# Expert rows added in the output itself, its first 128 rows made last from stored expert rows

### What is the reference?

```python
logits = xf @ w_router.T                       # xf: layernorm of x, 2048 x 512
probs = softmax(logits)
scores, idx = top_k(probs, 2)                  # two experts for each token
scores = scores / sum(scores)
out = 0
for e in range(8):                             # 512 -> 352 -> 512
    y = silu(xf @ w1[e].T) * (xf @ w3[e].T) @ w2[e].T
    out = out + cw[:, e:e + 1] * y             # cw: the token's score for e, else 0
x = x + out
```

### What was edited?

The scatters accumulate into the output itself, which holds x beforehand, and sum_rows and its copies are gone. The output's first 128 rows serve as the place to which empty slots add; slots of the first 128 tokens add there too. The x rows of the first 128 tokens are stored elsewhere (x2_first_rows). ScalarE stores every finished expert tile yo to device memory (slot_rows). At the end GpSimd gathers, from there, the two expert rows of each of the first 128 tokens; VectorE adds them to the x rows, and one DMA writes the output's first 128 rows. The places of the scatter (dest) are worked out on VectorE in steps of their own, behind the indices of the gathers (idx).

```diff
@@ -169,8 +169,8 @@
         idx = at("idx", [P, SLOT_COLS], 204, I32)
         tok = at("tok", [P, TILES], 204.25)
         iota8 = at("iota8", [P, NX], 204.3125)
-        dummy = at("dummy", [P, 1], 200.53125)
         padm = at("padm", [P, SLOT_COLS], 201)
+        token = at("token", [P, SLOT_COLS], 201.4375)
         destf = at("destf", [P, SLOT_COLS], 201.25)
         dest = at("dest", [P, SLOT_COLS], 207.25, I32)
         iota16 = at("iota16", [P, TILES], 204.34375)
@@ -204,6 +204,8 @@
 
         NG = 4
         xg = at("xg", [P, NG, E], 0)
+        x2_first = at("x2_first", [P, E], 36)
+        yg = at("yg", [P, TOPK, E], 38)
         xgTh = at("xgTh", [P, 2, EC, P], 8, F32R)
         xgTl = at("xgTl", [P, 2, EC, P], 12, F32R)
         act = at("act", [P, 2, F], 16)
@@ -217,12 +219,14 @@
         h3_d = nc.dram_tensor("h3_rows", [B * S, E], F32, kind="Internal").ap()
         split_d = nc.dram_tensor("split_weights", [P, NX, 2, 2, EC * F], F32, kind="Internal").ap()
 
-        sum_d = nc.dram_tensor("sum_rows", [B * S + P, E], F32, kind="Internal").ap()
+        y_d = nc.dram_tensor("slot_rows", [SLOT_TILES * P, E], F32, kind="Internal").ap()
+        x2_first_d = nc.dram_tensor("x2_first_rows", [P, E], F32, kind="Internal").ap()
 
         x_t = x.rearrange("b (t p) e -> p (b t) e", p=P)
         out_rows = out.rearrange("b s e -> (b s) e")
         h3_t = h3_d.rearrange("(t p) e -> p t e", p=P)
-        sum_t = sum_d.rearrange("(t p) e -> p t e", p=P)
+        out_t = out_rows.rearrange("(t p) e -> p t e", p=P)
+        y_t = y_d.rearrange("(j p) e -> p j e", p=P)
 
 
         x_in0, x_in1, x_in = sem("x_in0"), sem("x_in1"), sem("x_in")
@@ -271,6 +275,9 @@
         guT_full, guT_ready = sem("guT_full"), sem("guT_ready")
         down_full, yo_ready = sem("down_full"), sem("yo_ready")
         x2_stored, added, sent = sem("x2_stored"), sem("added"), sem("sent")
+        y_stored = [sem(f"y_stored{r}") for r in range(4)]
+        scol_ready, first_in, first_sum = sem("scol_ready"), sem("first_in"), sem("first_sum")
+        x2_first_in = sem("x2_first_in")
         dcol_ready, hot_g_ready = sem("dcol_ready"), sem("hot_g_ready")
         gates_full, gates_ready = sem("gates_full"), sem("gates_ready")
         block = ctx.enter_context(nc.Block())
@@ -418,24 +425,24 @@
             for t in range(TILES):
                 sp.wait_ge(ln3["out"], t + 1)
                 sp.dma_start(h3_t[:, t, :], h3[:, t % NH, :]).then_inc(h3_stored[t % NH], 16)
-                sp.dma_start(sum_t[:, t, :], X[:, t, :]).then_inc(x2_stored, 16)
+                sp.dma_start(out_t[:, t, :] if t else x2_first_d, X[:, t, :]).then_inc(x2_stored, 16)
                 if t % 3 == 2:
                     load_piece(0, t // 3)
             for e in range(1, NW):
                 load_expert(e)
 
-            sp.wait_ge(idx_ready, 1)
+            sp.wait_ge(gates_ready, 1)
+            sp.dma_start(x2_first[:, :], x2_first_d).then_inc(x2_first_in, 16)
             for e in range(NW, NX):
                 before = sp.value_load(cum_i[0:1, e - NW:e - NW + 1], min_val=0, max_val=SLOT_TILES)
                 sp.wait_ge(yo_ready, before + 1)
                 load_expert(e)
 
             sp.wait_ge(added, 16 * SLOT_TILES)
-            COPIES = 4
-            for n in range(COPIES):
-                rows = slice(B * S // COPIES * n, B * S // COPIES * (n + 1))
-                sp.dma_start(out_rows[rows, :], sum_d[rows, :]).then_inc(sent, 16)
-            sp.wait_ge(sent, 16 * COPIES)
+            sp.wait_ge(first_sum, TOPK)
+            sp.dma_start(out_t[:, 0, :], x2_first[:, :]).then_inc(sent, 16)
+            sp.wait_ge(x2_stored, 16 * TILES)
+            sp.wait_ge(sent, 16)
 
 
         @block.gpsimd
@@ -585,7 +592,7 @@
                     pool.wait_ge(added, 16 * j)
                 carry()
                 pool.indirect_dma_start(
-                    out=sum_d[:, :], out_offset=bass.IndirectOffsetOnAxis(ap=dcol[:, r:r + 1], axis=0),
+                    out=out_rows[:, :], out_offset=bass.IndirectOffsetOnAxis(ap=dcol[:, r:r + 1], axis=0),
                     in_=yo[:, r, :], in_offset=None, compute_op=ALU.add,
                 ).then_inc(added, 16)
 
@@ -603,6 +610,18 @@
                 if j + LAG < SLOT_TILES:
                     gather(j + LAG, (j + LAG) % 4, True)
                 scatter(j, j % 4)
+
+            for r in range(4):
+                pool.wait_ge(y_stored[r], 16 * ((SLOT_TILES - 1 - r) // 4 + 1))
+            for k in range(TOPK):
+                pool.tensor_copy(gcol[:, k:k + 1], slot[:, k, 0:1]).then_inc(scol_ready, 1)
+            pool.wait_ge(scol_ready, TOPK)
+            carry()
+            for k in range(TOPK):
+                pool.indirect_dma_start(
+                    out=yg[:, k, :], out_offset=None, in_=y_d[:, :],
+                    in_offset=bass.IndirectOffsetOnAxis(ap=gcol[:, k:k + 1], axis=0),
+                ).then_inc(first_in, 16)
 
 
         @block.scalar
@@ -760,12 +779,19 @@
                 act_e.wait_ge(down_full, j + 1)
                 if free:
                     act_e.wait_ge(added, 16 * (j - 3))
+                    act_e.wait_ge(y_stored[r], 4 * (j - r))
                 act_e.activation(yo[:, r, :], ps[:, 4 + r % 2, :], ACT.Copy,
                                  scale=gslot[:, bass.ds(j, 1)]).then_inc(yo_ready, 1)
+
+            def keep(j, r):
+                act_e.wait_ge(yo_ready, j + 2)
+                act_e.dma_start(y_t[:, bass.ds(j, 1), :], yo[:, r, :].unsqueeze(1)).then_inc(y_stored[r], 16)
 
             rows_T(0, 0, False)
             for j in range(4):
                 silu(j, j, j >= 2)
+                if j >= 2:
+                    keep(j - 2, j - 2)
                 rows_T(j + 1, (j + 1) % 4, j + 1 >= 2)
                 if j == 1:
                     act_e.wait_ge(gates_ready, 1)
@@ -774,14 +800,18 @@
             with act_e.Fori(1, ROUNDS) as i:
                 for r in range(4):
                     silu(4 * i + r, r, True)
+                    keep(4 * i + r - 2, (r - 2) % 4)
                     rows_T(4 * i + r + 1, (r + 1) % 4, True)
                     rows_out(4 * i + r - 1, (r - 1) % 4, True)
             for j in range(4 * ROUNDS, SLOT_TILES):
                 silu(j, j % 4, True)
+                keep(j - 2, (j - 2) % 4)
                 if j + 1 < SLOT_TILES:
                     rows_T(j + 1, (j + 1) % 4, True)
                 rows_out(j - 1, (j - 1) % 4, True)
+            keep(SLOT_TILES - 2, (SLOT_TILES - 2) % 4)
             rows_out(SLOT_TILES - 1, (SLOT_TILES - 1) % 4, True)
+            keep(SLOT_TILES - 1, (SLOT_TILES - 1) % 4)
 
 
         @block.vector
@@ -1064,7 +1094,6 @@
             step(dve.reciprocal(prec2[:, :], psum2[:, :]))
             step(dve.tensor_tensor(gate[:, :, :], gate[:, :, :],
                                    prec2[:, :].unsqueeze(2).to_broadcast([P, TILES, TOPK]), ALU.mult))
-            dve.tensor_scalar(dummy[:, :], tok[:, 0:1], float(B * S), None, ALU.add)
             dve.tensor_copy(gsplit[:, 0, :, :], gate[:, :, :].rearrange("p t k -> p k t"))
             dve.tensor_scalar(iota16[:, :], iota_j[:, 0:TILES], float(P), None, ALU.mult)
             dve.wait_ge(ranks_full, 1)
@@ -1120,10 +1149,17 @@
             dve.wait_ge(idx_full, 1)
 
             step(dve.tensor_scalar(padm[:, :], ps[:, 7, 0:SLOT_COLS], 0.0, None, ALU.is_equal))
-            step(dve.scalar_tensor_tensor(out=destf[:, :], in0=padm[:, :], scalar=dummy[:, 0:1],
+            step(dve.scalar_tensor_tensor(out=destf[:, :], in0=padm[:, :], scalar=tok[:, 0:1],
                                           in1=ps[:, 7, 0:SLOT_COLS], op0=ALU.mult, op1=ALU.add))
+            dve.tensor_scalar(idx[:, :], destf[:, :], -1.0, None, ALU.add).then_inc(idx_ready, 1)
+
+            step(dve.tensor_copy(token[:, :], ps[:, 7, 0:SLOT_COLS]))
+            dve.tensor_scalar(padm[:, :], token[:, :], float(P), None, ALU.is_le)
+            step(dve.scalar_tensor_tensor(out=destf[:, :], in0=token[:, :], scalar=float(P), in1=token[:, :],
+                                          op0=ALU.is_gt, op1=ALU.mult))
+            step(dve.scalar_tensor_tensor(out=destf[:, :], in0=padm[:, :], scalar=tok[:, 0:1], in1=destf[:, :],
+                                          op0=ALU.mult, op1=ALU.add))
             step(dve.tensor_scalar(dest[:, :], destf[:, :], -1.0, None, ALU.add))
-            dve.tensor_single_scalar(idx[:, :], dest[:, :], B * S - 1, ALU.bitwise_and).then_inc(idx_ready, 1)
 
             step(dve.tensor_tensor(gsplit[:, 1, :, :], gate[:, :, :].rearrange("p t k -> p k t"),
                                    gsplit[:, 0, :, :].bitcast(F32), ALU.subtract))
@@ -1182,6 +1218,13 @@
                 if j + 1 < SLOT_TILES:
                     rows_lo(j + 1, (j + 1) % 4)
             rows_gu_T(SLOT_TILES - 1, (SLOT_TILES - 1) % 4, True)
+
+            dve.wait_ge(x2_first_in, 16)
+            dve.wait_ge(first_in, 16 * TOPK)
+            for k in range(TOPK):
```

(3 more changed lines are left out.)

### Where does the old version spend its time?

The page is one execution under the profiler, slowest core; times in us unless marked ns, Lnnn a source line. Parts: engine busy times, 40 slices in busy tenths (PEclk is TensorE's granted clock), DMA queues, the critical chain, the costliest instruction groups (busy, mean ns, idle before and its releaser), DMA issues.

```text
span 1057.0 us, 16794 instructions
## 1 busy us (share of the span) xinstructions
PE 899.7 (85%) x5125; PEld 691.1 (65%) x5126; DVE 664.3 (63%) x1877; ACT 325.0 (31%) x912; POOL 307.5 (29%) x347
## 2 busy tenths in 40 slices
PE   4999998999999885977887877594899999999991
PEld 3787776778777764645555545364778778778770
DVE  6676877778686774899999999978222222222220
ACT  3453645555464552111111111130122222222220
POOL 4100001011010002744455552120344444444421
PEclk9998998999898977999999999695799999999995
DMA  8000000000000321444566543497547775644336
GB/s 329 1 2 1 2 2 2 0 0 0 1 2 1 144 97 50 166 154 155 190 203 203 174 166 111 163 332 299 206 71 212 215 205 108 182 72 72 65 40 179
DMA packets 34194, 120.99 MB, mean 114 GB/s; under 512 B 4320, under 2 KB 4320, under 8 KB 33440
## 3 DMA queue, kind: packets, MB, share of 16 engines
q1 hardware_dynamic: 25408, 99.93, 26.6%
q0 software_dynamic: 8736, 20.45, 10.6%
HBM read 78.68 MB, written 45.88 MB: 118 GB/s over the span
## 4 chain that ended last, share of the span: by engine, by line
PE 52%; DVE 29%; issue 10%; DMA 4%; ACT 2%; POOL 1%; SPq 1%; DVEq 1%; POOLq 0%; ACTq 0%
PE ps L1195 15%; PE ps L1458 14%; DVE QX L983 11%; PE ps L1478 9%; DVE terms L975 4%; PE ps L1252 3%; PE ps L1265 3%; DVE terms L978 3%; DMA wd<-w_down 2%; PE ps L1451 2%; DVE terms L971 1%; DVE sc L852 1%; PE ps L1205 1%; PE ps L1469 1%; PE ps L1279 1%
## 5 line engine op out<-in xcount | busy, mean ns | idle before, releaser
L1357 PE MATMUL ps<-kv,strip 128*128 128x320 f32 x640 | 192.2, 459 | 48.9 <-DVE terms L978 45.9
L1357 PEld LDWEIGHTS ps<-kv,strip 128*128 128x128 f32 x640 | 126.4, 201 | 114.5 <-issue 61.6
L1458 PE MATMUL ps<-whl,xgTh 128*128 x624 | 169.0, 353 | 3.3 <-DMA whl<-split_weights 1.8
L1458 PEld LDWEIGHTS ps<-whl,xgTh 128*128 128x128 f32 x624 | 108.5, 190 | 21.8 <-issue 21.8
L983 DVE TENSOR_REDUCE QX<-terms 128x2048 f32 (+1 forms) x32 | 119.4, 3731 | 0.9
L655 ACT ACTIVATE sc<-sc,nm 128x128 f32<-128x128 f32 (+1 forms) x256 | 112.8, 445 | 22.5 <-DVE nm L840 22.2
L1478 PE MATMUL ps<-wd,guT 128*128 (+1 forms) x234 | 107.0, 593 | 0.8 <-DVE guT L1157 0.8
L1155 DVE COPY guT<-ps 128x256 f32<-128x256 f32 x39 | 16.6, 425 | 135.7 <-PE ps L1469 135.7
L1458 PE MATMUL ps<-whl,xgTl 128*128 x312 | 101.0, 324 | 0.0
L460 POOL TENSOR_TENSOR rs<-ve,mhalf 128x2 f32<-128x2 f32 x16 | 11.4, 712 | 266.2 <-DVE ve L803 266.2
L521 POOL TENSOR_TENSOR kv<-cx 128x1280 f32 (+1 forms) x32 | 74.5, 2338 | 46.2 <-PE ps L1357 46.2
(11 more groups left out here) (174 smaller groups left out, 1689.6 us busy)
## 6 DMA issues: line engine op xcount, KB each, us to landing
whl<-split_weights SPq DMA_DIRECT2D x32, 704.0 KB, 6.1
split_weights<-xhi SPq DMA_DIRECT2D x16, 704.0 KB, 3.2
split_weights<-xlo SPq DMA_DIRECT2D x16, 704.0 KB, 4.9
strip<-kern_pad SPq DMA_DIRECT2D x32, 256.0 KB, 4.2
cx<-ctx_rev SPq DMA_DIRECT2D x1, 6144.0 KB, 18.1
wd<-w_down SPq DMA_DIRECT2D x8, 768.0 KB, 11.1
xraw<-w_up SPq DMA_DIRECT2D x8, 704.0 KB, 4.2
xraw<-w_gate SPq DMA_DIRECT2D x8, 704.0 KB, 4.6
```

The source lines that it names most:

```text
L1357: mm = pe.matmul(convolved(r)[:, B * lo:B * lo + B, 0:PAIRS], strip[:, r, P * (lo - m):P * (lo - m) + P], kv[:, r, B * m:B * m + B, :], st ...
L1458: mm = pe.matmul(ps[:, bank_w, 0:F], rows[:, r % 2, c, :], whl[:, bass.ds(e, 1), m, part, F * c:F * c + F].squeeze(1), start=(c == 0 and i ...
```

### How long did it take before?

| what | us |
|---|---|
| median of 3 runs (1055.07 to 1057.42) | 1055.39 |
| span of the profiled execution | 1057.0 |
| TensorE busy over the span | 899.7 (85%) |
| TensorE busy from 763 to 900 us | 137.00 of 137 |
| first expert tile's rows transposed on TensorE, from | 746.50 |
| last expert result yo ready (1033.48 + 0.69) | 1034.17 |
| four copies of sum_rows to the output, first issued | 1041.06 |
| issue to landing of these copies, shortest, median, longest | 6.3, 10.0, 13.6 |

### What happened to the run time?

New time over old: 0.9952, so close to no change.

| what | before | changed |
|---|---|---|
| median us, first measurement (4 executions each) | 1055.77 (1055.07 to 1057.42) | 1051.6 (1049.32 to 1051.8) |
| ratio, 95% interval | | 0.9952 (0.9938 to 0.9967) |
| median us, measured again on another chip (11 and 6 executions) | 1057.46 (1054.22 to 1060.18) | 1047.82 (1046.91 to 1049.43) |
| ratio, 95% interval | | 0.9907 (0.9888 to 0.9925) |
| span of the profiled execution | 1057.0 | 1049.9 |

The first measurement shows 4.2 us; the second, with more executions, shows 9.6 us. The two intervals do not meet, so the size of the gain needs an explanation. (1055.77 us is the median of four executions, one more than the three known ahead of the prediction.)

A forecast was written before the change was run, and what follows sets the result against it. TensorE was taken to wait for VectorE around the routing and to be busy throughout the expert loop, with copies filling the end. Terms -6.0 + 1.0 + 0.5 = -4.5 us gave 1050.9 us, range 1046.8 to 1054.2.

The forecast's parts named there:

- the end: After the last scatter's issue: the 15.9 us of copies go, gathers, addition and one store replace them, 6.0 us saved.
- second gather issued: At the kernel's end, GpSimd, free at 1038.0, issues the second of two gathers at 1041.1.
- 3.4 us to land: At the kernel's end, the second gather lands 3.4 us after its issue, at 1044.5.
- one addition: At the kernel's end, behind the second gather: a single addition of 0.7 us.
- a store of 3 us: At the kernel's end, the 256 KB store takes about 3 us after an issue of 0.5 us, reaching 1048.7.
- closing the program: After the final store: about 2.3 us more, as the copies were taken to have landed at 1054.7; end at 1051.0.
- The VectorE steps ahead of hot_g: Between the index matmul and hot_g: four more VectorE steps, 1.0 us added.
- Contention between the new stores of the expert tiles and the scatters: In the expert loop, sharing DMA engines: some longer scatters but no backlog, 0.5 us added on the end.
- The strongest way to slower: In the expert loop: a scatter pushed beyond 7.2 us; at 7.7 us, backlog about 19 us, time about 1070; slower 0.08.

### Why was the prediction right in its direction, and wrong in the size of its terms?

**The main cause.** The kernel is faster because the copy of the whole output at the end is gone. Before, four copies of 1 MB could only start when the last scatter had landed, and took 15.9 us from the first issue to the end of the program. With one copy of 256 KB in place of the 4 MB (the other output rows left out), and nothing else changed, 3.6 us were left and the kernel took 1044.6 us against 1056.2. The new end costs part of that: gathers, additions and a 256 KB store. From the last expert result to the program's end it takes 13.4 to 14.1 us in four traces with the new end, and 22.5 to 22.8 us in three traces with all four copies. That is 8.5 to 9.4 us saved.

**The prediction gave 6.0 us for this, and this is the term that missed most.** It priced the end from the issue of the last scatter on: second gather issued, 3.4 us to land, one addition, a store of 3 us, and then 2.3 us for "closing the program". The 2.3 us were misread. "Issue to landing, longest 13.6 us" was added to the first copy's issue at 1041.1, which gave 1054.7; but the copies are worked off one behind another, so the longest belongs to the last one, issued at 1043.0, and lands at 1056.6. The queue's waits of the kernel before say so: it waits 13.0 us for the copies from the end of their issue at 1043.6.

```profile
SPq L59 <- DMA out<-sum_rows: 13.0, 1, 13.0
```

So closing takes 0.4 us. In the changed kernel the last store is issued at 1047.39 and lands 2.0 us later, 0.5 us ahead of the span's end at 1049.9. The store was over-priced too, at 3 us and 0.5 us of issue; it took 2.0 us from the start of its issue. The Trainium skill, on its page "DMA: Bandwidth & Descriptors", section "Anatomy of one DMA — SWDGE (gpsimd) path", puts a nearly constant 2.0 us on a DMA issued by GpSimd, most of it the receipt from the target memory, and fits bytes / 436e3 us on top; carried over to this store, which SyncE issues, that would be 2.6 us for 256 KB, as an estimate. The trace has 2.0 us for the whole store, and the measurement decides.

Two smaller steps of the same chain missed in opposite ways. GpSimd issued the second gather 3.6 us after the start of the last scatter's issue, not 4.7: its next work starts 1.0 us after that start, not at the end of the 1.55 us of the row. And the prediction counted one addition of 0.7 us behind the second gather, as if the first could be made earlier; the code waits for both gathers ahead of both additions, which take 1.42 us. From the start of the last scatter's issue to the end of the program this gives 11.35 us in place of the forecast 14.6: 1.8 us less for closing, 1.5 for the store and 1.1 for the gathers' issue, against 0.3 us more until the second gather has landed and the additions start, and 0.8 for the additions with the step to the store.

**The VectorE steps ahead of hot_g, the operand that the gate matmuls wait for, were forecast at 1.0 us and cost about half of that.** The changed kernel has four more of them, and the gate matmuls start 0.85 us later. But in three of the five traces in which they do not start later, TensorE then waits about 0.3 us for the gather of the first tile. From the index matmul's result to the first tile's transposes it takes 10.38 us in all three traces with the four steps in front, and 9.5 to 10.1 us in the five without: 0.3 to 0.9 us. With these steps moved behind hot_g the changed kernel took 1048.4 us, and 1047.8 us unmoved, on the same chip: no difference that can be measured.

**Contention between the new stores of the expert tiles and the scatters, forecast at 0.5 us, did not show.** The expert loop behind its first tile took 279.56 to 279.65 us in all eight traces, with the stores and without. With the stores alone added to the kernel before, it took 1056.9 us against 1056.2, with an interval that holds zero. The strongest way to slower, a backlog of scatters, did not come: in the median they landed in 4.8 us (4.9 before), in a tile period of 7.2 us. Single scatters did go beyond the period, up to 9.7 to 10.5 us in the five traces with the stores, but up to 8.5 or 8.6 us in the three without as well, and the others made up for it. Over the whole loop the scatters waited 32.0 to 34.6 us for one another with the stores and 24.9 to 29.8 us without, on an engine with slack. The last scatter was issued 2.1 to 2.5 us after the last yo with the stores and 2.3 to 2.6 us after it without.

**Why the first measurement hit the forecast.** The sum of the terms as measured is about -8.9 + 0.5 = -8.4 us, and the forecast was -4.5. The first times showed -4.2 and the repeated ones, with more executions on another chip, -9.6 (interval of the ratio 0.9888 to 0.9925, or 7.9 to 11.8 us). The close hit therefore doesn't speak for the 4.5: it was luck. What the traces show is that the 730 us ahead of the expert loop vary: the same instructions took 731 us at a mean granted clock of 0.92 in one execution and 737 us at 0.90 in another. The kernel before alone ranged from 1053.4 to 1061.0 us in 23 executions. The two profiled executions of the first measurement were alike up to the routing, and their spans differ by 7.1 us. Even this is 1.1 us too little: in that one trace of the kernel before TensorE's clock rose early in the first tile (8.1 us long), while two kernels that leave this part as it was had 9.2 and 9.3 us. With such a first tile the two would lie 8.2 us apart.

The mean granted clock of each execution points to where the rest of the gap lies. Three of the changed kernel's four first executions had a mean of 0.918 and took 1051.5 to 1051.8 us; the fourth had 0.922 and took 1049.3 us. Of the six on the other chip one had 0.922 and took 1049.4 us, and five had 0.923 and took 1046.9 to 1048.4 us. So the two chips agree where the clock does, and the first median is one of executions with more of the low clock. One of the three at 0.918 is the profiled one, and the execution that matches it up to the routing, the profiled one of the kernel before, was no median execution: its span of 1057.0 stands for about 1059 us, 3 us above that kernel's median. For the kernel before, the clocks of the four first executions are not on record; their times, 1055.1 to 1057.4 us, are the middle of its 34 later ones (1053.4 to 1061.0 us). That the first comparison set low-clock executions of one against middling ones of the other fits all this, but without the four clocks it is not shown. (The means of the two kernels cannot be set side by side: the old end, 23 us at 0.53, pulls the mean down more than the new one, 13.9 us at 0.61.)

### What carries over to other kernels?

A copy of the whole output at the very end is paid in full, however cheap it looks in shares of the span: find out what must be last, and make only that last. Work added behind a scatter's issue can run while the scatter lands. To read when a group of DMAs ended, take the wait of the one that waits for them, not the longest latency added to the first issue. And where the clock of a long stage ahead of the change varies by more than the change is worth, compare traces from a common anchor (here the last expert result, and the index matmul's end), or take many executions.

### What did the runs show of the hardware?

- Executions of the same instructions differed by 6 us up to the routing, with TensorE's granted clock at 0.90 and 0.92 on average; the clock changes between 1.2 and 2.4 GHz in stretches that fall differently each time. The execution time goes with the mean: of 34 executions of the kernel before, those at 0.915 took 1060 to 1061 us, those at 0.919 took 1055.7 to 1057.0 and those at 0.923 and 0.924 took 1053.9 to 1054.4.
- After the routing, where TensorE is at 1.2 GHz and partly idle, its clock rose 5.7 us after the first tile's transposes in one trace and 8.3 to 8.8 us after them in seven others, whether VectorE had held TensorE up for 0.85 us more ahead of them (three) or not (four). Why it rose early in the one is open.
- A store of 256 KB from 128 partitions to device memory took 2.1 us from issue to landing in the median of the loop (2.0 to 9.2 us) and 2.0 us at the end. The same bytes took 4.7 us in the median between 700 and 710 us, where weights and other stores moved too and the DMA share was 1.0. One copy of 256 KB within device memory took 3.0 us, and four of 1 MB took about 15.5 us from the first issue to the last landing.
